# A four-layer image network on one core: the last feed-forward's statistics and root, the cosine projection, GpSimd's pairs and the last addition change places

## The diff under test

On VectorE the statistics of `ffn1` stand between the last difference and the last minimum of the mixing. On ScalarE `rest(14)`, the root of `ffn1`'s variances and a table load, stands in front of the copies of the projections, which come one by one. On TensorE the cosine projection follows the sine inverse. The `Tanh` of squeeze-excite moves one expansion up. The last addition and the store move down. GpSimd builds 5 pairs ahead for the next image where it built 6, the first two of them after the third minimum, the third after the first unfolding.

```diff
-WSLOTS = 6
+WSLOTS, AHEAD = 6, 5
 # SyncE
-                        if store:
-                            sp.wait_ge(ready["ffn1_out"], at["ffn1_out"] + 1)
-                            sp.dma_start(out[...], xw[:]).then_inc(ready["stored"], 16)
                         if a:
                             ...
                             move_sums(0)
                             move_rows(4)
+                        if store:
+                            sp.wait_ge(ready["ffn1_out"], at["ffn1_out"] + 1)
+                            sp.dma_start(out[...], xw[:]).then_inc(ready["stored"], 16)
+                        if a:
                             move_sums(1)
 # TensorE (the body of filter_out is the old one, for one part)
                         rest(14)
-                        if b:
-                            for part in (1, 0):
-                                ...  # projection of the part
+                        def filter_out(part):
+                            if not b:
+                                return
+                            pe.wait_ge(ready["mixed"], at["mixed"] + 4 - part)
+                            for k, (k0, fn) in enumerate(FTILES):
+                                for half_c in (0, 1):
+                                    m = pe.matmul(PC[0:fn, part, k * C:(k + 1) * C],
+                                                  spec[:, 4 + part, half_c, k0:k0 + fn], cst["f_w2"][:, half_c, :],
+                                                  start=(half_c == 0), stop=(half_c == 1))
+                            m.then_inc(ready["projected"], 1)
 # in inverse(part, js)
+                            if part == 1:
+                                pe.wait_ge(ready["differences"], at["differences"] + 4)
+                        filter_out(1)
                         expand((0, 1))
                         inverse(1, range(NFT))
-                        inverse(0, (0,))
-                        expand((2, 3))
+                        filter_out(0)
+                        expand((2,))
                         rest(15)
-                        inverse(0, (1, 2))
+                        expand((3,))
+                        inverse(0, (0, 1, 2))
                         rest(16)
 # ScalarE
-                        keep("E", (4, 5))
+                        keep("E", (4,))
                         gate(1)
-                        keep("E", (6, 7))
+                        keep("E", (5, 6, 7))
 ...
-                        if b:
-                            for part in (1, 0):
-                                ...  # copy of the part to U
                         rest(14)
+                        def filter_out(part):
+                            if b:
+                                act.wait_ge(ready["projected"], at["projected"] + 2 - part)
+                                A(U[:, part * NFT:(part + 1) * NFT, :], PC[0:FT, part, 0:NFT * C].rearrange("p (k c) -> p k c", c=C),
+                                  ACT.Identity).then_inc(ready["U"], 1)
+                        filter_out(1)
                         keep("E", (0, 1))
+                        filter_out(0)
                         ...  # odd_k
-                        keep("E", (2, 3))
+                        keep("E", (2,))
                         rest(15)
+                        keep("E", (3,))
                         rest(16)
 # VectorE: the last addition (two instructions to ffn1_out) goes from ahead of
 # layer0_out(0) to behind the group norm's output v; and in the mixing:
                                 dve.scalar_tensor_tensor(D, imag, im, P, ALU.mult, ALU.subtract).then_inc(ready["differences"], 1)
+                                if half_c == 1 and c:
+                                    token_stats("ffn1", PD, st2, mv2)
                                 ...
                                 dve.scalar_tensor_tensor(spec[:, 4, half_c, :], D, 0.0, Q, ALU.min, ALU.subtract).then_inc(ready["mixed"], 1)
 # rest(14) on VectorE keeps shift_tokens and scale_tokens
 # GpSimd
-                                            gp.wait_ge(ready["mixed"], at["mixed"] + 4)
+                                            gp.wait_ge(ready["mixed"], at["mixed"] + 3)
+                                    if p == 2 and b:
+                                        gp.wait_ge(ready["sides"], at["sides"] + 3)
 ...
-                        matrices(range(WSLOTS, 8))
+                        matrices(range(AHEAD, 8))
 ...
-                        matrices(range(WSLOTS), of_next=True)
+                        matrices(range(AHEAD), of_next=True)
```

More of the change, by code:

```diff
@@ L400, in _ @@
                             move_rows(2)
-                        if store:
-                            sp.wait_ge(ready["ffn1_out"], at["ffn1_out"] + 1)
-                            sp.dma_start(out[bass.ds(i - 3, 1)].rearrange("o c t -> (o c) t"), xw[:]).then_inc(ready["stored"], 16)
                         if a:
@@ L408, in _ @@
                             move_rows(4)
+                        if store:
+                            sp.wait_ge(ready["ffn1_out"], at["ffn1_out"] + 1)
+                            sp.dma_start(out[bass.ds(i - 3, 1)].rearrange("o c t -> (o c) t"), xw[:]).then_inc(ready["stored"], 16)
+                        if a:
                             move_sums(1)
@@ L420, in _ @@
                             if a:
-                                sp.wait_ge(ready["matrices"], at["matrices"] + PAIRS - WSLOTS)
+                                sp.wait_ge(ready["matrices"], at["matrices"] + PAIRS - AHEAD)
                             for s in range(RIN):
@@ L480, in conv @@
                                         pe.wait_ge(ready[f"rows_moved{p // 4}"], at[f"rows_moved{p // 4}"])
[L481 to L484, removed]
+                                    if nth and p < AHEAD:
+                                        pe.wait_ge(ready["first_matrices"], at["first_matrices"] - AHEAD + p + 1)
+                                    if p >= AHEAD:
+                                        pe.wait_ge(ready["matrices"], at["matrices"] + p - AHEAD + 1)
                                     if p % 2 == 0:
@@ L1100, in _ @@
                             keep("C", (8,))
-                        if b:
-                            for part in (1, 0):
+                        rest(14)
+                        def filter_out(part):
+                            if b:
                                 act.wait_ge(ready["projected"], at["projected"] + 2 - part)
@@ L1105, in _ @@
                                   ACT.Identity).then_inc(ready["U"], 1)
-                        rest(14)
+                        filter_out(1)
                         keep("E", (0, 1))
+                        filter_out(0)
                         if b:
@@ L1243, in rest @@
                                 return
[L1244 to L1250, removed]
+                            if k == 6:
+                                token_stats("la", PD, st2, mv2)
+                                shift_tokens("la", mv2, r2[:], nm2[:])
+                                layer1_out()
+                                scale_tokens("la", xt2, PD, r2[:], nm2[:])
+                            elif k == 14:
+                                shift_tokens("ffn1", mv2, r2[:], nm2[:])
+                                scale_tokens("ffn1", xt2, PD, r2[:], nm2[:], tiles=8)
                             elif k in (2, 3, 4, 16, 17, 18):
@@ L1272, in _ @@
                         scale_projections()
[L1273 to L1278, removed]
                         layer0_out(0)
@@ L1306, in _ @@
                             dve.tensor_scalar(v[:], x1[:], gs[:, 2:3], gs[:, 3:4], ALU.mult, ALU.add).then_inc(ready["gn_out"], 1)
+                        if store:
+                            dve.wait_ge(ready["ffn1_y16"], at["ffn1_y16"] + 1)
+                            dve.tensor_scalar(y16[:], y16[:], b2q[1][:, 0:1], None, ALU.add).then_inc(ready["ffn1_yb"], 1)
+                            dve.wait_ge(ready["ffn1_yb"], at["ffn1_yb"] + 1)
+                            dve.tensor_tensor(xw[:], xw[:], y16[:], ALU.add).then_inc(ready["ffn1_out"], 1)
                         if b:
@@ L1430, in _ @@
                             rest(13)
+                            if c:
+                                token_stats("ffn1", PD, st2, mv2)
                         rest(14)
@@ L1480, in matrices @@
                                         gp.wait_ge(ready["conv_pe"], at["conv_pe"] + PAIRS - WSLOTS + 1 + p)
-                                else:
+                                elif p >= WSLOTS:
                                     gp.wait_ge(ready["conv_pe"], at["conv_pe"] + p - WSLOTS + 1)
+                                elif nth:
+                                    gp.wait_ge(ready["conv_pe"], at["conv_pe"])
                                 for t in (0, 1):
@@ L1533 @@
```

(2 more changed lines are left out.)

## The program it belongs to

```python
# layer 0: router -> expand (1x1) -> per-image 5x5 depthwise -> squeeze-excite -> 1x1, + x
# layer 1: group norm, best 8 of a 7x7 window by cosine, softmax, two linear maps, + x
# layer 2, attention (the "mixing"): t = t + f(_ln_t(t))
h = relu(bn(einsum('bnc,hc->bnh', x, w1)))
X = fft(h, axis=1, norm='ortho')
xr = relu(X.real * rd - X.imag * idg + rb)
xi = relu(X.imag * rd + X.real * idg + ib)
y = ifft(xr + 1j * xi, axis=1, norm='ortho').real
o = bn(einsum('bnh,ch->bnc', y, w2))
# layer 2, feed-forward: t = t + ffn(_ln_t(t)), quantised to 8 and 16 bit floats ("ffn0")
# layer 3: t = t + linear_attention(_ln_t(t))         ("la")
#          t = t + ffn(_ln_t(t))                      ("ffn1", "the last feed-forward")
```

## Baseline

| | |
|---|---|
| time, median of 3 runs | 6653.37 us (6645.35 to 6653.75) |
| profiled execution | 6644.19 us, span 6642.4 us |
| granted TensorE clock, mean | 0.979 |
| TensorE busy | 6266.1 us, 94% |
| VectorE busy | 4392.7 us, 66% |
| ScalarE busy | 3617.9 us, 54% |
| GpSimd busy | 2430.5 us, 37% |

### Its profile

How to read it: one execution, slowest core, us unless ns; L and a number is a source line. 1 busy time by engine, 2 the same in 40 slices (tenths; PEclk the granted TensorE clock), 3 DMA queues, 4 the chain that set the end, 5 groups by cost and what they waited for, 6 DMA issues and landing times. The chain is left out here.

```text
span 6642.4 us, 130352 instructions
## 1 busy us (share of the span) xinstructions
PE 6266.1 (94%) x47744; PEld 4327.3 (65%) x47744; DVE 4392.7 (66%) x14119; ACT 3617.9 (54%) x8525; POOL 2430.5 (37%) x2576
## 2 busy tenths in 40 slices
PE   4899999998999999999999989999999899999986
PEld 3666666666666666666666666666666566666664
DVE  1566667666677677667667666676677676766664
ACT  2455555555555555455555555555555555555553
POOL 3333343343443343333433433433433333433420
PEclk9999999999999999999999999999999999999996
DMA  4233333232332332332332332332332323323310
GB/s 100 50 76 65 64 78 70 60 76 59 68 79 60 68 79 61 65 79 59 71 77 60 69 69 60 76 75 56 76 76 55 74 63 67 78 63 66 77 44 6
DMA packets 775623, 443.87 MB, mean 67 GB/s; under 512 B 383985, under 2 KB 762115, under 8 KB 774946
## 3 DMA queue, kind: packets, MB, share of 16 engines
q1 hardware_dynamic: 774946, 435.15, 31.3%
HBM read 23.76 MB, written 19.27 MB: 6 GB/s over the span
## 5 line engine op out<-in xcount | busy, mean ns | idle before, releaser
L1486 POOL TENSOR_TENSOR wmat<-c_diag,kerg 128x320 f32<-128x320 f32 x2304 | 2081.4, 940 | 2687.5 <-issue 1230.3
L491 PE MATMUL PA<-hR,wmat 128*64 128x196 f32 x23040 | 2208.6, 336 | 119.7 <-PEq L1517 59.2
L491 PEld LDWEIGHTS PA<-hR,wmat 128*64 128x64 f32 x23040 | 1542.2, 136 | 743.1 <-issue 469.9
L554 PE MATMUL PB<-accC,wps 128*96 128x448 f32 (+3 forms) x1280 | 476.7, 514 | 17.1 <-DVE wps L1163 17.1
L871 ACT ACTIVATE accR<-PA 128x392 f32<-128x392 f32 x576 | 286.5, 497 | 351.4 <-PE PA L491 338.7
L520 PE MATMUL PA<-xcur,c_exp_w 96*128 96x392 f32 x1024 | 427.5, 532 | 8.1 <-ACT h1p L881 1.3
L881 ACT ACTIVATE h1p<-PA,bn 128x392 f32<-128x392 f32 x512 | 338.6, 678 | 171.4 <-PE PA L520 161.8
L1505 POOL TENSOR_TENSOR v<-enh,x 96x784 f32<-96x784 f32 x64 | 119.4, 1865 | 788.4 <-DVE enh L1380 788.4
L937 ACT ACTIVATE room<-PD 128x784 f16<-128x784 f32 x320 | 263.1, 822 | 256.3 <-PE PD L458 256.3
L1342 DVE TENSOR_TENSOR big<-PC,c_mask 112x308 f32<-112x308 f32 (+2 forms) x448 | 200.5, 448 | 304.1 <-PE PC L699 304.1
L554 PEld LDWEIGHTS PB<-accC,wps 128*96 128x96 f32 (+1 forms) x1280 | 190.9, 164 | 307.0 <-issue 206.6
(11 more groups left out here) (229 smaller groups left out, 11349.2 us busy)
## 6 DMA issues: line engine op xcount, KB each, us to landing
hR<-h1p SPq DMA_DIRECT2D x1024, 106.0 KB, 2.3
hR<-h1p SPq DMA_DIRECT2D x512, 212.0 KB, 4.9
accC<-accR SPq DMA_DIRECT2D x512, 196.0 KB, 3.5
hR<-h1x SPq DMA_DIRECT2D x512, 53.0 KB, 4.6
kerg<-kernp SPq DMA_DIRECT2D x512, 50.0 KB, 2.4
xcur<-in_x SPq DMA_DIRECT2D x64, 294.0 KB, 5.2
out_dram<-xw SPq DMA_DIRECT2D x64, 294.0 KB, 6.4
accC<-accR SPq DMA_DIRECT2D x128, 98.0 KB, 2.7
```

The costliest lines, as they stand in the source:

```text
L491: ins = pe.matmul(PA[64 * t:64 * t + 64, bank("C", q), p % 2 * CW:(p % 2 + 1) * CW], wmat[:, p % WSLOTS, t, dx].rearrange("p c r -> p (c r ...
L554: m = pe.matmul(PB[0:C, r, 0:ACOL[r]], wps[0:kept, n, :], data, start=(n == 0), stop=(n == NB - 1))
L1486: m = gp.tensor_tensor(wmat[:, p % WSLOTS, t], cst["diag"][:].unsqueeze(1).unsqueeze(3).to_broadcast([128, K5, GC, ROUT]), taps.unsqueeze( ...
```

## A guess before measuring

TensorE, busy 94% of the span, was taken to set the pace; a 2.16 us wait less 0.50 us of gains, for 64 images, added 106 us to 6653, or 6759. It predicted 6757 us, range 6700 to 6800.

## Timing with the edit

New time over old: 1.0466, so slower.

The changed kernel takes 6959.5 us (median of 6 runs, 6932.46 to 6994.37), the kernel before 6653.56 us (6 runs): a ratio of 1.0466, 95% interval 1.045 to 1.0482. It is 306 us slower where 104 were forecast, and above the range of 6700 to 6800 us.

What follows compares the result with a forecast made beforehand.

Steps and rivals of the forecast that it cites:

- where the wait arises, and how long it is: TensorE before the sine inverse: first copy into `U` ends at 3047.42, needed at 3045.26, a new wait of about 2.16 us.
- the gains: TensorE's waits for `wps` (3.1 us in 12 images) and transposed rows (2.9 us in 12) go: 0.50 us an image.
- the last addition and GpSimd's pairs: Addition moves to a VectorE gap with GpSimd idle; pairs come well before use; both counted as nothing.
- TensorE's work was taken to last as long as before: TensorE behind the sine inverse's wait: all shifted 2.16 us late; the sum holds only 2.16 - 0.50 us an image.
- The clock term: Slower TensorE products behind the wait: the prediction names no such term and adds nothing for it.
- The forecast's one route to a gain: Root and table load not holding the copy past 3045.26: only 32 us of gains, 6621 us; faster by over 0.2% given 0.08.

## Afterwards

### Why the prediction missed

**The main cause.** The changed kernel is slower by 306 us because ScalarE takes the root of the last feed-forward's variances and loads a table (1.28 us) before it copies the sine projection out, and TensorE, busy 94% of the span before, stands idle 2.39 us a pass for that copy. With that one line put back behind the copy, and all else of the change kept, the kernel took 6619 us, faster than the 6654 it started from. Of the 306 us about a third is the wait less the small gains; about two thirds are a fall of TensorE's clock, to half, behind the wait in 45 of 63 passes. With filler products in the wait, which leave the copy just as late, the clock fell there in no pass and the kernel took 6752 us and not 6960.

**Right: where the wait arises, and how long it is.** The chain was forecast as statistics 0.63 us sooner, then 2.74 us to the table load, 1.28 us for it and 0.49 us for the copy, against TensorE's need for it 3.06 us after the projection began: a wait of 2.16 us. It measured 2.35 us in the pass shown and 2.39 us on the mean; the 0.2 us more are mostly the 0.14 us between the copy's end (3077.31) and the inverse's start (3077.45) and TensorE's being ready 2.90 us after the projection began. The Trainium skill, "ScalarE: Activation LUTs", "What ACT_TABLE_LOAD costs", gives about 1283 ns for the load itself and about 1380 ns of drain with it. The trace has 1.28 us for the load, and agrees. It shows no such drain: the root ends at 3075.51, the load runs from 3075.52 to 3076.80, and the copy starts at 3076.82.

**Right: the gains.** Taking away TensorE's waits for the squeezed pointwise weights (`wps`) and the feed-forward's transposed rows (`xq`) was priced at 0.50 us a pass, 32 us in all. Over the whole trace the two fell from 33.7 to 3.0 us. With the copy back in front the kernel is 0.5% under the one before (interval 0.9932 to 0.9967), about 35 us. That the last addition and GpSimd's pairs cost nothing that offsets this was right as well.

**The step that failed: TensorE's work was taken to last as long as before.** The sum was "2.16 - 0.50 = 1.66 us for each of 64 images", wait and gains alone, with all work behind the wait shifted but not stretched. That part of the sum holds by itself: 6759 us was reckoned, and 6752 us was measured once filler kept the engine busy. The clock term was put at nothing without a reason. In the changed kernel TensorE's clock falls from 2.4 to 1.2 GHz about 1 us after the wait ends and stays there for some 10 us (in 45 of 63 passes), in which sixteen projection records take 2.86 and not 1.55 us. Over the span its products take 217.8 us more than before, 3.4 us a pass, which is more than the wait. Against the same kernel with the copy in front they take 190.2 us more, and against the one with filler, the filler left out, 228.0 us more; so the wait's share of it is about 190 to 228 us. The Trainium skill, "TensorE: Matmul & The Clock Gate", "Part 1: The HAM clock gate", says that a gate passes only part of the clock's pulses according to how busy the engine has lately been. The runs agree: wait or filler in the same place, and nothing else changed, gave a granted clock of 0.942 or 0.976.

**How the clock's cost grows with the wait.** Each row is a kernel; the last is the changed one with the wait filled. The third column counts the passes in which the clock fell within 3 us of the inverse's start.

| wait before the sine inverse, us a pass | granted clock | passes of 63 with a fall there | TensorE busy, us | time, us |
|---|---|---|---|---|
| 0 (before) | 0.979 | 0 | 6266.1 | 6654 |
| 0.02 (changed, sine copy ahead of root and load) | 0.969 | 0 | 6293.7 | 6619 |
| 0.95 (changed, table load behind the copy) | 0.976 | 2 | 6260.5 | 6645 |
| 1.45 (before, with ScalarE's move alone) | 0.974 | 8 | 6293.9 | 6755 |
| 2.39 (the changed kernel) | 0.942 | 45 | 6483.9 | 6960 |
| 0.26, with 2.19 of filler | 0.976 | 0 | 6255.9 without filler | 6752 |

Up to 1.45 us the cost is mostly the wait's own length; at 2.39 us it is not. The kernel of 1.45 us differs from the others that wait in TensorE's order too, so no exact point can be read between them. The mean clock and the busy time do not follow the wait alone: the kernel with almost no wait has 0.969 and 27.6 us more of busy time than before, from falls elsewhere in the pass.

The forecast's one route to a gain, that the root and the load would not hold the copy up past TensorE's need, gave 6621 us. It did not come true in the changed kernel, but the run with the copy put in front is that case, and it took 6619 us. That the two agree so closely is in part luck: in its trace TensorE's idle time fell by 43.9 us and not by 32, and its busy time grew by 27.6 us, which the forecast put at nothing.

### What to carry to other kernels

When an engine's fixed order is changed, look at what another, nearly saturated engine wants from it next, and put roots and table loads behind the small copy that engine waits for. Price an idle stretch of TensorE in two terms, its length and the slower products behind it; the second can be the larger, as here (218 us beside a wait of 150), and rows of equal work on both sides of a wait (1.55 and 2.86 us) show it at once. The kernel with filler shows that the second term can be had back even where the wait stays (6752 and not 6960 us), but moving the copy to the front is better (6619 us). A bundle of moves can hide one bad line among good ones: put back one at a time before giving up the bundle.

### What the runs showed of the hardware that was not expected

Behind an idle stretch of 2.39 us in an otherwise busy TensorE the clock was halved for some 10 us in 45 of 63 passes; behind one of 0.95 us in the same place it fell in 2. The clock then stayed low even while TensorE was fully busy: it was at 0.50 through the whole of 3082 to 3086.

With the copy put back in front, no long wait was left there, and yet the granted clock was 0.969 to 0.971 in its five runs, below the 0.974 to 0.981 of the kernel before beside it. In the pass looked at, short waits of 0.24, 0.27 and 0.40 us lie between 3052 and 3056, in the last feed-forward, and the clock is low for a short time some 8 us later, in the midst of fully busy windows:

```profile
core 0: us, PE busy (x) PEld busy (x) DVE busy (x) ACT busy (x) POOL busy (x), PEclk, DMA share, GB/s
3060.00:3064.00 4.00, 4.00 (x29) 2.60 (x27) 2.88 (x18) 1.34 (x4) 3.36 (x4) 0.88 0.00 0
3064.00:3068.00 4.00, 4.00 (x9) 1.87 (x8) 0.00 (x0) 2.63 (x4) 3.96 (x5) 0.69 0.02 6
3068.00:3072.00 4.00, 4.00 (x12) 1.63 (x11) 1.31 (x3) 1.90 (x4) 1.27 (x2) 1.00 0.88 180
```

It is what the expansions' 595 ns tell, and TensorE's busy time is 27.6 us above that of before. Such falls, 3 to 28 us behind the inverse's start, are not peculiar to this kernel, but it has the most of them: of 62 passes (the last two, in which the pipeline runs empty, are left out) 52 have one, 263 us at the lower level in all, against 11 passes and 133 us in the kernel before and 21 to 28 passes in the other four kernels. The kernel before has like waits in that stretch (0.24, 0.25, 0.22 and 0.41 us in one pass). What brings the clock down more often is open; no run took it apart.
